# A vision tower: the embedding stage unrolled in a new order, its tokens kept by grid column, ten of its tiles normalised on GpSimd

## The chip, the core and the metric

One core of one Trainium2 chip. The metric is the device time of one launch in microseconds (us); lower is better. TensorE (PE, with its weight loads as PEld), VectorE (DVE), ScalarE (ACT) and GpSimd (POOL) run their own instruction streams in order and meet at semaphores; SyncE (SP) issues the transfers.

## What is computed

64 images of 96x96x3 are cut into 6x6 patches of 16x16x3, so there are 2,304 tokens of 768 numbers. The reference, cut to what matters:

```python
h = patches @ W                       # 768 -> 256
h = h + attention(layernorm(h))       # latent attention, 16 heads, latent width 72, causal in an image
h = h + ffn(layernorm(h))             # quantised gate/up/down, 256 -> 1024 -> 256
# attention: kv = x @ latent_w + latent_b ; q = x @ Wd[head] + Wd_b[head] ; softmax(q kv^T / 4) kv -> out_w
```

Float32 accuracy is kept by splitting operands into a high and a low part and adding three products (high by high, low by high, high by low).

## The kernel before, in words

Three stages, each a block that all engines leave together. The first embeds and normalises the tokens, the second is the attention in 8 groups of 8 images (288 tokens each), the third the feed-forward part.

**The embedding stage** works on 18 tiles of 128 tokens. A block `k` (0 to 2) of 128 image rows of patches is loaded into `xr`, two blocks of which fit; tile `t = 6 * k + w` takes grid column `w` of it. For one tile: GpSimd gathers the 768 numbers of each token into `xo` (L244, two buffers); TensorE turns them in six transposes (L401); ScalarE rounds the result into `xT_hi` (L258) and VectorE takes the rest into `xT_lo` (L306); TensorE embeds with 18 matmuls of 256 columns (L414); ScalarE copies the result to `h` (L266); VectorE takes the statistics (L317, L320), ScalarE the root (L268), VectorE the reciprocal (L322) and the normalised tile `xn` (L326); TensorE turns `xn` in two transposes (L425); ScalarE and VectorE split it into `xnT_hi` (L271) and `xnT_lo` (L330), float16.

`xnT_hi` and `xnT_lo` hold tokens in their natural order, so the 128 tokens of a tile, one of six columns of the grid, are written with a step of six elements (`column`).

The order is one function for all engines, `tower`: in step `t` each engine does its part of tile `t + 1` up to the split, then its part of tile `t` from the embedding to the normalisation, then the last split of tile `t - 1`. Four tiles of each of the first two blocks run in a hardware loop; the others are written out.

**The weights of the attention** come in the same stage. SP issues, in this order: the token weights, the two halves of block 0, block 1, all attention weights (`wd`, `lat`, `out_w`, biases), then block 2, once GpSimd has gathered block 0. From tile 7 on, VectorE takes their largest magnitudes (`ranges`, L340 to L370), which gives scales that are powers of two, and in the last tiles ScalarE and VectorE split the scaled `wd` into `wq_hi` and `wq_lo` (L285, L387, read with a step of 288 bytes, in two halves of 1152 numbers a partition) and `lat` into two parts.

**The attention stage** makes for each group 9 chunks of queries (`q_chunk`, L627: six matmuls of 288 columns each, moving operand `xnT_hi` or `xnT_lo`) and one chunk of keys, the tenth. ScalarE rounds each query chunk into `qp` (L797), VectorE takes the rest (L904). After a group's keys TensorE goes on to the output projection (L717), with the scores of a later group (L652) put between its matmuls; those need the queries, moved by a transfer and tiled by VectorE (L918, `qt_memory`). ScalarE writes the projected output to `outT` (L889), reading PSUM with a step of 24 bytes.

Of the kernel before, what the change touches and what calls it, by code (L numbers as in the profile page):

```python
# [5 lines left out]
ALU = mybir.AluOpType  # L6
ACT = mybir.ActivationFunctionType
AX = mybir.AxisListType
# [6 lines left out]
P = 128  # L15
# [45 lines left out]
def vit_tower(nc, x, consts, tok_w, lat_w, lat_b, wd_w, wd_b, out_w, out_b, w_gate, w_up, w_down, out):  # L61
# [3 lines left out]
    with ExitStack() as whole:  # L65
# [15 lines left out]
        xnT_hi = sb("xnT_hi", [P, KC, TOKENS], F16)  # L81
        xnT_lo = sb("xnT_lo", [P, KC, TOKENS], F16)
# [29 lines left out]
        with ExitStack() as one:  # L112
# [9 lines left out]
            most = sb("most", [P, 4], F32, one)  # L122
# [13 lines left out]
            x_in = [sem("x_in0"), sem("x_in1")]  # L136
            x_half_in = sem("x_half_in")
            x_ordered = sem("x_ordered")
            x_half_ordered = sem("x_half_ordered")
# [24 lines left out]
            def plain(dve):  # L164


                dve.wait_ge(memsets, 3)

            block = one.enter_context(nc.Block())

            def tower(eng, first, step, weights=None):


                first()
                for k in range(BLOCKS - 1):
                    for w in range(2):
                        step(k, w, w, k > 0 or w > 0, True, True)
                        if k == BLOCKS - 2 and weights:
                            weights(w)
                    with eng.Fori(1, GRID // 2) as pair:  # L180
                        for u in range(2):
                            step(k, 2 * pair + u, u, True, True, True)
                for w in range(GRID):
                    step(BLOCKS - 1, w, w % 2, True, True, w < GRID - 1)
                    if weights:
                        weights(2 + w)
                step(BLOCKS - 1, GRID, 0, True, False, False)

            def since(t, n):

                return not isinstance(t, int) or t >= n

            def column(xnT, k, w):

                if isinstance(w, int) and w == 0:
                    k, w = k - 1, GRID
                view = xnT[:, :, k * P * GRID:(k + 1) * P * GRID].rearrange("p c (t w) -> p c t w", w=GRID)
                return view[:, :, :, bass.ds(w - 1, 1)].rearrange("p c t o -> p c (t o)")

            @block.sync  # L200
            def _(sp):
                for k in range(BLOCKS):
                    if k == 0:
                        sp.dma_start(tokw[:, :, :], tok_w.rearrange("(c p) n -> p c n", p=P)).then_inc(tokw_in, 16)

                        sp.dma_start(xr[:, 0, 0:HALF, :, :].rearrange("p a w r -> p (a w r)"),
                                     x_rows[0:P, 0:HALF * GRID * RUN]).then_inc(x_half_in, 16)
                        sp.dma_start(xr[:, 0, HALF:PATCH, :, :].rearrange("p a w r -> p (a w r)"),
                                     x_rows[0:P, HALF * GRID * RUN:PATCH * GRID * RUN]).then_inc(x_in[0], 16)
                        continue  # L210
                    if k == 2:

# [10 lines left out]
                    if k >= 2:  # L223
                        sp.wait_ge(x_ordered, GRID * (k - 1))
                    sp.dma_start(xr[:, k % 2, :, :, :].rearrange("p a w r -> p (a w r)"),
                                 x_rows[k * P:(k + 1) * P, :]).then_inc(x_in[k % 2], 16)

            @block.gpsimd
            def _(pool):

                for t in range(TILES):
                    k, w = divmod(t, GRID)
                    if t == 0:
# [6 lines left out]
                        continue  # L240
                    pool.wait_ge(x_in[k % 2], 16 * (k // 2 + 1))
                    if t >= 2:
                        pool.wait_ge(x_transposed, t - 1)
                    pool.tensor_scalar(xo[:, t % 2, :].rearrange("p (a r) -> p a r", r=RUN), xr[:, k % 2, :, w, :],  # L244
                                       1.0, None, ALU.mult).then_inc(x_ordered, 1)

            @block.scalar
            def _(act):
# [3 lines left out]
                nc.scalar.copy(tokw_hi[:, :, :], tokw[:, :, :]).then_inc(tokw_hi_done, 1)  # L252

                def x_high(t, u):
                    act.wait_ge(x_transposed, t + 1)
                    if since(t, 2):
# [3 lines left out]
                def step(k, w, u, has_last, has_tile, has_next):  # L260
                    t = GRID * k + w
                    if has_next:
                        x_high(t + 1, 1 - u)
                    if has_tile:
                        act.wait_ge(embedded, t + 1)
                        nc.scalar.copy(h[:, bass.ds(BLOCKS * w + k, 1), :], ps[:, 4 + u:5 + u, 0:C]).then_inc(h_kept, 1)  # L266
                        act.wait_ge(mv_done, t + 1)
                        nc.scalar.activation(std[:, u:u + 1], mv[:, u, 1:2], ACT.Sqrt, bias=eps[:, 0:1]).then_inc(std_done, 1)  # L268
# [1125 lines left out]
```

## Time and profile before

| | |
|---|---|
| median of 3 runs | 468.76 us (468.42 to 472.08) |
| the profiled execution | 469.41 us, of which the span of the trace is 467.6 us |
| TensorE, matmuls | 340.4 us busy, 73% of the span |
| VectorE | 330.2 us busy, 71% |
| ScalarE | 264.0 us busy, 56% |
| GpSimd | 192.5 us busy, 41% |

The engines' shares are means over three stages with different limits. The embedding stage runs from the start to 100.7 us, the attention to about 357 us, the feed-forward part to the end. A row of a timeline gives the start, the duration, the engine, the line, what is written and from what, and in brackets how long the engine had been idle and what released it; a row that groups a line gives busy us, the mean ns of one instruction, and the idle time before them. Durations contain the time an instruction needs to drain, in which the next may start: the distance between two starts is what the first one costs a full engine.

### The profile page before, as it was taken

How to read it: one execution, taken by the hardware profiler on the slowest of the kernel's cores; microseconds unless marked ns; L12 is line 12 of the kernel's file. 1: busy time of each engine (PE TensorE's matmuls, PEld its weight loads, DVE VectorE, ACT ScalarE, POOL GpSimd, SP SyncE). 2: the span in 40 equal slices, each digit the busy share in tenths (PEclk: the TensorE clock that was granted, in tenths of full speed). 3: DMA queues.
4: the chain of work that ended last, by engine and by line, in shares of the span. 5: the costliest groups of instructions: out<-in, count | busy, mean ns of one | idle time of the engine just before them, and what ended most of it. 6: DMA issues, size and time to landing. Idle time of an engine off the chain costs nothing. (4 is left out here: it accounts for less than half of the span.)

```text
span 467.6 us, 9257 instructions
## 1 busy us (share of the span) xinstructions
PE 340.4 (73%) x3281; PEld 256.2 (55%) x3281; DVE 330.2 (71%) x737; ACT 264.0 (56%) x432; POOL 192.5 (41%) x211
## 2 busy tenths in 40 slices
PE   0887787555849588978697997868866567678784
PEld 0777786534647556757475775735544234344442
DVE  2478788755687596777949777647563789998792
ACT  2355554633548465573636566357613368888795
POOL 1856451020131152340605243082011878888573
PEclk9999998769768689999999997969779599999899
DMA  8943000003122514232241423562300000010001
GB/s 323 292 118 158 2 0 0 1 4 112 52 63 63 167 53 134 84 92 100 78 149 50 145 77 87 192 211 77 110 5 2 0 0 13 22 36 22 25 34 57
DMA packets 33408, 37.57 MB, mean 80 GB/s; under 512 B 7776, under 2 KB 32608, under 8 KB 32864
## 3 DMA queue, kind: packets, MB, share of 16 engines
q1 hardware_dynamic: 33088, 37.05, 24.9%
q8 instruction: 19, 0.31, 0.3%
q10 hardware_dynamic: 288, 0.10, 0.2%
q14 instruction: 13, 0.11, 0.1%
HBM read 13.55 MB, written 2.36 MB: 34 GB/s over the span
## 5 line engine op out<-in xcount | busy, mean ns | idle before, releaser
L1062 POOL TENSOR_TENSOR e<-s,top 128x64 f32<-128x64 f32 (+4 forms) x40 | 22.1, 584 | 115.1 <-DVE top L947 115.1
L797 ACT ACTIVATE qp<-ps,qbias 128x288 f16<-128x288 f32 x72 | 35.9, 502 | 27.1 <-PE ps L627 26.5
L717 PE MATMUL ps<-z_hi,ow_hi 128*128 128x288 f16 x144 | 44.4, 308 | 5.9 <-DVE z_lo L996 4.3
L627 PE MATMUL ps<-xnT_hi,wq_hi 128*128 128x288 f16 (+1 forms) x144 | 44.4, 309 | 4.2 <-PEq L112 2.4
L244 POOL TENSOR_SCALAR xo<-xr 128x768 f32<-128x768 f32 x17 | 36.1, 2129 | 27.6 <-PE ps L401 27.6
L652 PE MATMUL ps<-kst,qt_memory 72*128 72x8 f16 (+3 forms) x768 | 33.0, 174 | 19.4 <-DVE qt_memory L918 19.4
L904 DVE SCALAR_TENSOR_TENSOR qp<-ps,qbias,qp 128x288 f16<-128x288 f32 x72 | 35.6, 502 | 13.0 <-ACT qp L797 12.6
L627 PE MATMUL ps<-xnT_lo,wq_hi 128*128 128x288 f16 (+1 forms) x144 | 44.3, 308 | 0.0
L717 PE MATMUL ps<-z_lo,ow_hi 128*128 128x288 f16 x144 | 44.2, 307 | 0.0
L717 PE MATMUL ps<-z_hi,ow_lo 128*128 128x288 f16 x144 | 44.1, 307 | 0.0
L627 PE MATMUL ps<-xnT_hi,wq_lo 128*128 128x288 f16 (+1 forms) x144 | 44.1, 307 | 0.0
L819 ACT COPY y<-ps 72x512 f32<-72x512 f32 x64 | 36.4, 577 | 12.8 <-PE ps L691 12.4
L689 PE MATMUL ps<-aT,v 108*72 108x512 f16 x64 | 26.6, 420 | 23.0 <-DVE aT L963 16.2
L652 PEld LDWEIGHTS ps<-kst,qt_memory 72*128 72x128 f16 x768 | 29.5, 99 | 23.8 <-issue 17.6
L414 PE MATMUL ps<-tokw_hi,xT_hi 128*128 128x256 f32 x108 | 33.7, 312 | 11.2 <-DVE xT_lo L306 11.2
L1231 POOL TENSOR_TENSOR square<-relu 128x1024 f32<-128x1024 f32 x18 | 34.1, 1893 | 18.7 <-ACT relu L1262 16.8
L889 ACT ACTIVATE outT<-ps,obias,out_scale 128x288 f32<-128x288 f32 (+1 forms) x16 | 9.4, 589 | 49.4 <-PE ps L717 49.4
L1066 POOL TENSOR_TENSOR z_lo<-z,z_hi 128x1728 f16<-128x1728 f32 (+1 forms) x8 | 26.3, 3291 | 24.9 <-DVE z_hi L993 24.9
L918 DVE COPY qt_memory<-qT_memory 72x1024 f16<-72x1024 f16 x64 | 22.2, 417 | 19.5 <-DMA qT_memory<-qp 19.5
L1072 POOL TENSOR_TENSOR a<-e,rtotal 128x64 f32<-128x64 f32 (+4 forms) x40 | 23.8, 627 | 27.2 <-DVE rtotal L959 27.2
L993 DVE CAST z_hi<-z 128x864 f16<-128x864 f32 x24 | 32.9, 1385 | 2.2 <-DMA z<-y 2.2
L414 PE MATMUL ps<-tokw_hi,xT_lo 128*128 128x256 f32 x108 | 32.0, 296 | 0.0
(166 smaller groups left out, 998.5 us busy)
## 6 DMA issues: line engine op xcount, KB each, us to landing
qT_memory<-qp SPq DMA_DIRECT2D x72, 144.0 KB
z<-y SPq DMA_DIRECT2D x72, 144.0 KB
xr<-in_x_dram SPq DMA_DIRECT2D x2, 2304.0 KB, 11.7
xr<-in_x_dram SPq DMA_DIRECT2D x2, 1152.0 KB, 8.6
out_dram<-h SPq DMA_DIRECT2D x18, 128.0 KB, 1.7
wd<-in_L_attn_Wd_w_dram SPq DMA_DIRECT2D x2, 576.0 KB
z<-in_L_attn_out_w_dram SPq DMA_DIRECT2D x9, 128.0 KB
qT_memory<-in_L_ffn_w_gate_dram SPq DMA_DIRECT2D x1, 1024.0 KB, 5.3
```

What stands on the lines that cost most here:

```text
L244: pool.tensor_scalar(xo[:, t % 2, :].rearrange("p (a r) -> p a r", r=RUN), xr[:, k % 2, :, w, :], 1.0, None, ALU.mult).then_inc(x_ordered, 1)
L414: mm = pe.matmul(ps[:, 4 + u, 0:C], a[:, u, c, :], wt[:, c, :], start=(c == 0 and n == 0), stop=(c == FC - 1 and n == 2))
L627: mm = pe.matmul(ps[0:m, Q_BANKS[c % 3], 0:GT], w, xt[:, kc, bass.ds(g * GT, GT)], start=(n == 0), stop=(n == 3 * KC - 1))
L652: mm = pe.matmul(dst, rows, keys, start=(part == 0), stop=(part == 2))
L689: pe.matmul(ps[0:L, Y_BANKS[b], :].rearrange("p (h j t) -> p j h t", j=NJ, t=T8), v[:, i, :], aT[:, n, b * NJ * P:(b + 1) * NJ * P], start ...
L717: mm = pe.matmul(ps[:, m, 0:GT], w[:, c, m * P:(m + 1) * P], zz[:, c, :], start=(n == 0), stop=(n == 3 * LC - 1))
L797: nc.scalar.activation(qp[:, c, 0, :], ps[:, Q_BANKS[c % 3], 0:GT], ACT.Identity, bias=qbias[:, c:c + 1]).then_inc(q_hi, 1)
L819: nc.scalar.copy(y[:, :, i * TOK:i * TOK + NJ * T8], ps[0:L, Y_BANKS[i % 2], :].rearrange("p (h t) -> p h t", h=H)).then_inc(y_kept, 1)
L904: dve.scalar_tensor_tensor(out=qp[:, c, 1, :], in0=ps[:, Q_BANKS[c % 3], 0:GT], scalar=qbias[:, c:c + 1], in1=qp[:, c, 0, :], op0=ALU.add, ...
L993: dve.tensor_copy(z_hi[:, part, :], z[:, part, :]).then_inc(z_hi_done, 1)
L1066: pool.tensor_tensor(z_lo[:, z_dve(g):LC, :], z[:, z_dve(g):LC, :], z_hi[:, z_dve(g):LC, :], ALU.subtract).then_inc(z_lo_pool, 1)
L1231: pool.tensor_tensor(square[:, s % 2, :], relu[:, s % 2, :], relu[:, s % 2, :], ALU.mult).then_inc(square_done, 1)
```

## The change

All of it but the last hunks is in the embedding stage.

- `tower` and its loops are gone; every engine runs over `STEPS`, 21 steps written out. In step `s` TensorE embeds tile `s`, turns `xo` of tile `s + 2`, and turns `xn` of tile `s - 2`. ScalarE copies `h` of tile `s - 1`, rounds tile `s + 1`, takes the root of `s - 1`, and rounds `xnT_hi` of `s - 3`. VectorE follows in the same pattern. GpSimd gathers tile `s + 3`.
- The transposes of tile 0 start on the first half of block 0.
- Tiles 8 to 17 are normalised by GpSimd behind its gather, tiles 0 to 7 by VectorE as before.
- The magnitudes are taken in steps 8 to 12 and 14, `out_w` in two parts; `wd` is split in four parts instead of two, in steps 15 to 18.
- `xnT_hi` and `xnT_lo` hold tokens by grid column, so a tile's writes are contiguous. A group's 288 tokens are then six pieces of 48. The query matmuls take them in that order, and ScalarE and VectorE put the queries back in the natural order as they read PSUM (step 192 bytes). For the keys the moving operand itself is read in the natural order (step 768 bytes).
- On SP the sequence of transfers stays as it was; each block of x has a semaphore of its own.

```diff
-        xnT_hi = sb("xnT_hi", [P, KC, TOKENS], F16)
-        xnT_lo = sb("xnT_lo", [P, KC, TOKENS], F16)
+        xnT_hi = sb("xnT_hi", [P, KC, GRID, BLOCKS * P], F16)
+        xnT_lo = sb("xnT_lo", [P, KC, GRID, BLOCKS * P], F16)
...
+            def kept(xnT, t):
+                k, w = divmod(t, GRID)
+                return xnT[:, :, w, k * P:(k + 1) * P]
...
+                for t in range(3):
+                    reorder(t)
+                for s in STEPS:
+                    if tile_in(s + 3):
+                        reorder(s + 3)
+                    t = s - 1
+                    if tile_in(t) and t >= DVE_NORMS:
+                        u = t % 2
+                        pool.wait_ge(rstd_done, t + 1)
+                        pool.wait_ge(xn_transposed, t - 1)
+                        pool.tensor_scalar(xn[:, u, :], tile_of(t), mv[:, u, 0:1], rstd[:, u:u + 1], ALU.subtract, ALU.mult).then_inc(normed, 1)
...
+                x_low(0)
+                for s in STEPS:
+                    t = s - 1
+                    if tile_in(t):
+                        u = t % 2
+                        dve.wait_ge(h_kept, t + 1)
+                        dve.bn_stats(stats[:, u, :], tile_of(t)).then_inc(stats_done, 1)
+                        dve.wait_ge(stats_done, t + 1)
+                        if t >= 2:
+                            dve.wait_ge(normed, t - 1)
+                        dve.bn_aggr(mv[:, u, :], stats[:, u, :]).then_inc(mv_done, 1)
+                    if tile_in(s + 1):
+                        x_low(s + 1)
+                    if tile_in(t):
+                        dve.wait_ge(std_done, t + 1)
+                        dve.reciprocal(rstd[:, u:u + 1], std[:, u:u + 1]).then_inc(rstd_done, 1)
+                    if tile_in(t) and t < DVE_NORMS:
...
+                    ranges(s)
+                    t = s - 3
+                    if tile_in(t):
+                        dve.wait_ge(xn_hi, t + 1)
+                        dve.tensor_tensor(kept(xnT_lo, t), ps[:, 6 + t % 2, 0:C].rearrange("p (k t) -> p k t", k=KC),
+                                          kept(xnT_hi, t), ALU.subtract).then_inc(xn_split, 1)
+                    if 0 <= s - 15 <= W_PARTS:
+                        weights_low(s - 15)
...
+                    if s == 11:
+                        pe.wait_ge(prep, 10)
+                        pe.wait_ge(xn_split, 9)
+                        pe.transpose(ps[0:3, 6, C:C + P], most[:, 0:3], ident[:, :]).then_inc(most_turned, 1)
...
-                            mm = pe.matmul(ps[0:m, Q_BANKS[c % 3], 0:GT], w, xt[:, kc, bass.ds(g * GT, GT)],
+                            tokens = xt[:, kc, :, bass.ds(g * (GT // GRID), GT // GRID)]
+                            if c == LC:
+                                tokens = tokens.rearrange("p w r -> p r w")
+                            mm = pe.matmul(ps[0:m, Q_BANKS[c % 3], 0:GT], w, tokens,
...
-                        nc.scalar.activation(qp[:, c, 0, :], ps[:, Q_BANKS[c % 3], 0:GT], ACT.Identity, bias=qbias[:, c:c + 1]).then_inc(q_hi, 1)
+                        nc.scalar.activation(qp[:, c, 0, :].rearrange("p (r w) -> p r w", w=GRID), by_row(ps[:, Q_BANKS[c % 3], 0:GT]), ACT.Identity, bias=qbias[:, c:c + 1]).then_inc(q_hi, 1)
```

## Rows read from the trace of the kernel before

**Rows 1.** Busy time by stretch, instructions as x, then clock, DMA share, GB/s
```profile
20.00:40.00 20.00, 17.43 (x140) 16.04 (x139) 15.17 (x32) 12.17 (x23) 11.55 (x6) 1.00 0.63 194
...
80.00:100.00 20.00, 10.18 (x62) 8.90 (x61) 15.19 (x30) 11.45 (x16) 0.00 (x0) 0.79 0.00 1
```

**Rows 2.** Timeline, VectorE and GpSimd, one tile of the loop: start, duration, instruction
```profile
55.09 1.07 DVE L306 TENSOR_TENSOR xT_lo<-ps,xT_hi 128x768 fp32r<-128x768 f32 x1
56.10 0.40 DVE L317 BATCH_NORM_STATS2 stats<-h 128x6 f32 x1
56.60 0.18 DVE L320 BATCH_NORM_AGGREGATE mv<-stats 128x2 f32<-128x6 f32 x1
57.14 0.17 DVE L322 RECIPROCAL rstd<-std 128x1 f32<-128x1 f32 x1 [0.36 <-ACT std L268]
57.34 0.77 DVE L326 TENSOR_SCALAR xn<-h,mv,rstd 128x256 f32 x1
58.19 1.04 DVE L330 TENSOR_TENSOR xnT_lo<-ps,xnT_hi 128x256 f32 x1
58.93 1.08 DVE L306 TENSOR_TENSOR xT_lo<-ps,xT_hi 128x768 fp32r<-128x768 f32 x1
...
55.84 2.13 POOL L244 TENSOR_SCALAR xo<-xr 128x768 f32<-128x768 f32 x1 [3.28 <-PE ps L401]
```

**Rows 3.** Timeline, weight loads of TensorE, one tile that nothing held up
```profile
33.51 0.20 PEld L425 LDWEIGHTS ps<-ident,xn 128*128 128x128 f32 x2 [0.29 <-issue]
33.73 0.64 PEld L401 LDWEIGHTS ps<-ident,xo 128*128 128x128 f32 x6
34.34 0.19 PEld L414 LDWEIGHTS ps<-tokw_hi,xT_hi 128*128 128x128 f32 x1
...
36.12 0.19 PEld L414 LDWEIGHTS ps<-tokw_hi,xT_hi 128*128 128x128 f32 x1
```

**Rows 4.** Groups by line, embedding stage: busy us, mean ns, idle before and releaser
```profile
L330 DVE TENSOR_TENSOR xnT_lo<-ps,xnT_hi 128x256 f16<-128x256 f32 x10 | 10.3, 1027 | 2.2 <-ACT xnT_hi L271 2.1
L271 ACT CAST xnT_hi<-ps 128x256 f16<-128x256 f32 x10 | 10.1, 1014 | 0.1
...
L266 ACT COPY h<-ps 128x256 f32<-128x256 f32 x10 | 3.7, 374 | 4.2 <-PE ps L414 4.0
```

**Rows 5.** Timeline, the weights' preparation on VectorE and ScalarE
```profile
44.69 1.30 DVE L340 TENSOR_REDUCE most<-wd 128x1 f32<-128x1152 f32 x1
...
70.37 2.50 DVE L340 TENSOR_REDUCE most<-z 128x1 f32<-128x2304 f32 x1
...
84.44 2.40 ACT L285 ACTIVATE wq_hi<-wd,shrink 128x1152 f16<-128x1152 f32 x1
...
86.87 2.28 DVE L387 SCALAR_TENSOR_TENSOR wq_lo<-wd,shrink,wq_hi 128x1152 f16<-128x1152 f32 x1 [0.97 <-ACT wq_hi L285]
```

**Rows 6.** Timeline: embeddings 1, 9, 18; first query matmul
```profile
16.41 0.39 PE L414 MATMUL ps<-tokw_hi,xT_hi 128*128 128x256 f32 x1
...
46.98 0.38 PE L414 MATMUL ps<-tokw_hi,xT_hi 128*128 128x256 f32 x1 [1.72 <-DVE xT_lo L306]
...
94.31 0.37 ACT L266 COPY h<-ps 128x256 f32<-128x256 f32 x1 [0.41 <-PE ps L414]
...
100.73 0.40 PE L627 MATMUL ps<-xnT_hi,wq_hi 128*128 128x288 f16 x1 [2.41 <-PEq L112]
```

**Rows 7.** Groups by line, last stage: the normalisation on GpSimd
```profile
L1222 POOL TENSOR_SCALAR xn<-h,mv,rstd 128x256 f32<-128x256 f32 x18 | 21.9, 1220 | 18.2 <-DVE rstd L1336 18.2
```

**Rows 8.** Groups by line and one wait, attention stage from 205 us on
```profile
L904 DVE SCALAR_TENSOR_TENSOR qp<-ps,qbias,qp 128x288 f16<-128x288 f32 x29 | 14.2, 499 | 1.2 <-ACT qp L797 1.1
L797 ACT ACTIVATE qp<-ps,qbias 128x288 f16<-128x288 f32 x28 | 14.1, 503 | 4.4 <-PE ps L627 4.1
...
L889 ACT ACTIVATE outT<-ps,obias,out_scale 128x288 f32 x8 | 4.7, 590 | 27.5 <-PE ps L717 27.5
...
PE ps L652 <- DVE qt_memory L918: 2.8, 3, 1.4
```

More of the change, by code:

```diff
@@ L121, in vit_tower @@
             lat = sb("lat", [P, KC, L], F32, one)
-            most = sb("most", [P, 4], F32, one)
+            most = sb("most", [P, 5], F32, one)
             bias_most = sb("bias_most", [P, 2], F32, one)
@@ L162, in vit_tower @@
             w_split = sem("w_split")
-            def plain(dve):
-                dve.wait_ge(memsets, 3)
             block = one.enter_context(nc.Block())
[L171 to L198, printed above, removed]
+            STEPS = range(TILES + 3)
+            DVE_NORMS = 8
+            W_PARTS = 2 * KC
@@ L200, in _ @@
             @block.sync
             def _(sp):
[L202 to L210, printed above, removed]
+                sp.dma_start(tokw[:, :, :], tok_w.rearrange("(c p) n -> p c n", p=P)).then_inc(tokw_in, 16)
@@ L211, in _ @@
+                for half in range(2):
+                    sp.dma_start(xr[:, 0, half * HALF:(half + 1) * HALF, :, :].rearrange("p a w r -> p (a w r)"),
+                                 x_rows[0:P, half * HALF * GRID * RUN:(half + 1) * HALF * GRID * RUN]).then_inc(x_in[0] if half else x_half_in, 16)
+                for k in range(1, BLOCKS):
                     if k == 2:
+                        sp.wait_ge(x_ordered, GRID)
+                    sp.dma_start(xr[:, k % 2, :, :, :].rearrange("p a w r -> p (a w r)"), x_rows[k * P:(k + 1) * P, :]).then_inc(x_in[k], 16)
+                    if k == 1:
@@ L269, in step @@
-                    if has_last:
-                        act.wait_ge(xn_transposed, t)
-                        nc.scalar.copy(column(xnT_hi, k, w), ps[:, 7 - u, 0:C].rearrange("p (k t) -> p k t", k=KC)).then_inc(xn_hi, 1)
-                act.wait_ge(memsets, 2)
-                def weights(part):
-                    if part < 5:
-                        return
-                    kc = part - 5
-                    act.wait_ge(prep, 14)
-                    if kc == KC:
+                        if t >= 2:
+                            act.wait_ge(rstd_done, t - 1)
@@ L288, in _ @@
-                tower(act, lambda: x_high(0, 0), step, weights)
             @block.vector
@@ L391, in _, with weights_low @@
-                tower(dve, lambda: x_low(0, 0), step, weights)
+                def weights_low(n):
+                    dve.wait_ge(w_hi_done, n + 1)
+                    if n < W_PARTS:
+                        kc, m, src = wd_part(n)
+                        dve.scalar_tensor_tensor(out=wq_lo[:, kc].rearrange("p c l h -> p (c l) h")[:, m, :], in0=src,
+                                                 scalar=shrink[:, 0:1], in1=wq_hi[:, kc].rearrange("p c l h -> p (c l) h")[:, m, :],
+                                                 op0=ALU.mult, op1=ALU.subtract).then_inc(w_split, 1)
+                        return
+                    for k in range(KC):
+                        ins = dve.scalar_tensor_tensor(out=lat_lo[:, k, :].rearrange("p (l c) -> p l c", l=8),
+                                                       in0=lat[:, k, :].rearrange("p (c l) -> p l c", l=8), scalar=shrink[:, 1:2],
+                                                       in1=lat_hi[:, k, :].rearrange("p (l c) -> p l c", l=8),
+                                                       op0=ALU.mult, op1=ALU.subtract)
+                    ins.then_inc(w_split, 1)
@@ L442, in weights @@
+                    if s == 13:
+                        pe.wait_ge(prep, 14)
+                        pe.wait_ge(xn_split, 11)
                         pe.matmul(ps[:, 6, C:C + 3], ones[0:3, :], pow_diag[:, :], start=True, stop=True).then_inc(pow_spread, 1)
-                tower(pe, lambda: None, step, weights)
         with ExitStack() as two:
```

223 lines of the change are left out of this document (106 added, 117 removed).

## The prediction, made before the changed kernel ran

> **What bounds the kernel now.** I read the page first and then the stages one by one, because the change sits almost wholly in the first. The embedding stage lasts until the first query matmul at 100.73 [rows 6]. The table of stretches shows two regimes in it [rows 1]: between 20 and 40 us TensorE is busy 17.43 of 20 at full clock, from 80 to 100 us 10.18 of 20 at a granted clock of 0.79. The timeline of VectorE says why. It runs one tile from 55.09 to 58.93, that is in 3.84 us, hardly without a pause [rows 2], and all tiles of the loops have that distance. TensorE needs less: in a tile that nothing held up the two transposes of `xn` cost 33.73 - 33.51 = 0.22, the six of `xo` 34.34 - 33.73 = 0.61, and the 18 matmuls six intervals, of which five are 36.12 - 34.34 = 1.78, so 2.14; together 2.97 [rows 3]. VectorE sets the pace, and from the ninth tile on the weights' preparation is added to it.
>
> **Contiguous writes.** The split of the normalised tile takes 1.03 on VectorE and 1.01 on ScalarE for 256 numbers, while ScalarE copies 256 contiguous ones from PSUM in 0.37 [rows 4]; what differs is the step of the writes. On VectorE the reading next to it is the statistics of 256 numbers, 0.40 [rows 2]. By distance between starts the split costs 58.93 - 58.19 = 0.74 and the split behind it 56.10 - 55.09 = 1.01 [rows 2]. I take 0.4 for the first and 0.9 for the second: 0.45 less a tile. The bounds are nothing and 0.75.
>
> **The order.** Now VectorE waits for the root within its tile (0.36) [rows 2]; behind the change the low part of the next tile lies there. A tile on VectorE then costs: statistics 0.5, aggregate 0.2, split of `xT` 0.9, reciprocal 0.2, normalisation 0.4 to 0.8, split 0.4; 2.6 to 3.0 for tiles 0 to 7, and 2.2 where GpSimd normalises. TensorE gets each input a step ahead. I take 3.05 a tile, TensorE's 2.97 and a little for handovers; the bounds are 2.97 and 3.4.
>
> **The normalisation on GpSimd** costs it 1.22 [rows 7]. With the gather, 2.13 [rows 2], that is 3.35 a tile, above TensorE's 2.97, but only in steps 9 to 14, since the gathers end three tiles ahead: 6 * 0.38 = 2.3 too much. A gather begun in one step is needed at the end of the next, some 3 us after it is done, which covers it. If that cover were gone it would cost the 2.3. That VectorE's normalisation takes 0.77 here, and ends at 58.11 when the gather ends at 57.97 [rows 2], shows the two engines in each other's way; for such waits I allow 1 us over the stage. The Trainium skill (SBUF — State Buffer, Terms) states that the two share a port pair and that the loser waits for the whole instruction. This row agrees with it, and by it alone eight normalisations on VectorE, each held for up to 2.13, would lose far more than 1 us.
>
> **The weights' preparation** stays on VectorE: two maxima over `wd` at 1.30, one over `out_w` at 2.50 [rows 5], some 2.5 of small steps, in steps 8 to 14. Seven tiles at 2.2 plus 0.4, the normalisation of tile 7, and these 7.6 make 23.4, and TensorE's share is 7 * 3.0 = 21. So VectorE is behind in steps 8 to 11. In step 11 TensorE has a new wait: the transpose of the maxima needs `ranges(11)` and the split of tile 8, the last thing of VectorE's step, and embedding 12 is queued behind it. I take 24 for steps 8 to 14. Then `wd`: each quarter costs 2.40 / 2 on ScalarE and 2.28 / 2 on VectorE [rows 5], which with their 2.2 is 3.4 a step; with 0.7 in two steps TensorE embeds tiles 15 to 17 in 3.4 + 3.4 + 2.2 = 9.0.
>
> **The sum of the stage.** The first embedding is at 16.41 [rows 6] and moves to about 16.2, since half of tile 0 is turned early but gathers come at 2.13 each. Tiles 0 to 7: 8 * 3.05 = 24.4, against 46.98 - 16.41 = 30.57 now. Tiles 8 to 17: 24 + 9.0 + 1 = 34, against 94.21 - 46.98 = 47.2 now (the copy behind the last embedding starts at 94.31, 0.1 after it) [rows 6]. From the last embedding to the first query matmul now 6.5 [rows 6]; the same chain with cheaper splits, the slower GpSimd normalisation and two quarters of `wd` in it, 6.1. Total 16.2 + 24.4 + 34 + 6.1 = 80.7 against 100.73: 20.0 less. A part of it is TensorE's clock, which was 0.79 in the last 20 us, behind its pauses [rows 1], and which should now stay up.
>
> **What it costs later.** Query chunks: ScalarE and VectorE take 0.50 each [rows 8] and will read PSUM with a step of 192 bytes. The nearest row is `outT`, 288 numbers read with a step of 24 bytes in 0.59 with a second operand for the scale [rows 8]; against 0.50 that leaves at most 0.09. I take 0. The upper bound is the strided read of `wd` from SBUF: 1152 numbers in 2.40 and 2.28, less 0.2 to start, is 1.9 and 1.8 ns each [rows 5]; 288 of them are 0.52 to 0.55, plus 0.2, so 0.22 more for each instruction. Keys: the moving operand is read with a step of 768 bytes, six matmuls a group. TensorE takes 256 columns in 0.119 [rows 3], so 288 in about 0.13. No row shows it reading with a step. Bounds: nothing, and 1.8 ns a column, 0.52, so 6 * 0.39 = 2.3 a group. Nearest is what a step did to the other engines, from about 1 ns to 1.8: I take a doubling, 0.8 a group. What lies behind it is the output and the scores, and there TensorE waits for the tiled queries up to 1.4, in three of three groups 2.8 / 3 = 0.9 on average [rows 8]; the delay falls into that wait. I take 1 us over all groups. The Trainium skill (SBUF — State Buffer, Door 1: The DMA port swizzle) speaks against both edits: accesses pay for each new line of 16 bytes in SBUF and of 8 bytes in PSUM. The `wd` rows agree with the first; for the second the `outT` row shows at most 0.09. What it would make of the time is the third rival.
>
> The sum against the profiled execution: 469.4 - 20.0 + 1 = 450.4. It lies 0.65 above the median of the runs, so 449.8; I say 450.
>
> **Rivals.**
> First, the gain is smaller because another engine sets the pace (0.17). GpSimd's normalisation waits for the reciprocal, and the next gather is queued behind it; with VectorE late by 2 us in steps 8 to 14 the cover of 3 us is used up. A step is then 2.13 + 1.22 + 1 of waiting = 4.35, seven of them 30.4 in place of 24. With 3.2 for the first eight tiles (+1.2) the time is 450 + 6.4 + 1.2 = 458. For it speaks that GpSimd is already at 3.35 of 3.0; against it that only six gathers are concerned.
> Second, the keys are read at 1.8 ns a column (0.12): 2.3 less 0.9 of cover is 1.4 in seven groups, 10: 460. The `wd` rows speak for it; against it, TensorE is not one of the engines in them.
> Third, the other side (0.05): every strided read costs 1.8 ns, PSUM too. VectorE is full in the first half of a group; 9 * 0.22 = 2.0 in 8 groups is 16, with the keys 26: 476, slower than before. It decides from 0.13 an instruction on (9 * 8 * 0.13 = 9.4 and the keys' 10 use up the 20). The `outT` row speaks against it.
> Fourth, the change hardly does what it says (0.05): the order has a chain of waits of its own and a tile stays at 3.6, so that 18 * 0.24 = 4.3 are gained: 465. For it: ten tiles were written out already, and the transfers keep their sequence, so neither the unrolling nor the token weights bring anything. Against it, VectorE's own instructions add up to 3.0 at most.
> Fifth, more than forecast (0.06): tiles at 2.97 and no wait in step 11, 3 to 5 us better: 445.
>
> **How the numbers follow.** The forecast has 0.55: 446 to 455, its own range. The first two lie at 458 and 460, the fifth at 445: 444 to 463 leaves out the third and the fourth, and some tails, about 0.15. A change of 1% (4.7 us) is about what a measurement of this kernel can tell from none. Faster than 464: 0.55 + 0.17 + 0.12 + 0.06 = 0.90, less 0.02 for a combination of rivals, 0.88. Within 1%: 0.07. Slower: 0.05.
>
> **What would show it.** Distance between first matmuls of tiles 3 to 7: 3.0 to 3.1; TensorE's clock 1.00 from 15 to 75 us; first query matmul at 81 us; the split on both engines near 0.4; a wait of 1 to 2 us at step 11; query instructions at 0.50 and key matmuls at twice the others' distance. Query instructions above 0.6, or TensorE waiting for gathers from tile 11 on, would prove it wrong.

## The result and the profile after

The changed kernel takes 466.51 us (464.15 to 468.56, 13 runs) against 469.09 us for the kernel before; the ratio is 0.9923, 95% interval 0.9897 to 0.995. It is faster by 0.8%. The forecast was 450 us, 4% faster, and its range ended at 463. The traces stand 5.8 us apart (spans of 461.8 and 467.6), more than the medians' 2.6, because the profiled execution of the changed kernel, 464.15 us, is the fastest of its 13.

The page of the changed kernel, its first lines and part 2, in 40 slices of 11.5 us:

```profile
span 461.8 us, 9162 instructions
...
PE 359.7 (78%) x3281; PEld 259.1 (56%) x3281; DVE 314.2 (68%) x731; ACT 255.2 (55%) x434; POOL 206.2 (45%) x221
...
PE   0799795877888897997997979868965666677784
...
PEclk9999999778696899798898897979878599999899
```

Two things are to be seen. TensorE's busy time has grown from 340.4 us to 359.7 with the same 3281 matmuls, so matmuls have become longer. And the clock column shows 0.9 or more in the first seven slices, to 81 us, and less than 0.9 in about two thirds of those that follow until 350 us, the attention stage.

The three stages, by the first query matmul and the first sum of the last stage (VectorE, 128x512):

```profile
83.14 0.40 PE L633 MATMUL ps<-xnT_hi,wq_hi 128*128 128x288 f16 x1 [1.99 <-PEq L112]
...
351.48 0.69 DVE L1326 TENSOR_TENSOR h<-h,ps 128x512 f32<-128x512 f32 x1 [4.19 <-PE ps L1205]
```

and the same sum in the kernel before:

```profile
357.30 0.69 DVE L1320 TENSOR_TENSOR h<-h,ps 128x512 f32<-128x512 f32 x1 [4.19 <-PE ps L1199]
```

| stage | before | after | difference |
|---|---|---|---|
| embedding, to the first query matmul | 100.73 [rows 6] | 83.14 | -17.6 |
| attention | 256.6 | 268.3 | +11.8 |
| feed-forward, to the end of the span | 110.3 | 110.3 | 0.0 |

So the embedding stage gave nearly what was forecast, and two thirds of it went again in a stage of which the change touched only how tokens are read. One trace gives a stage to within a few us only: the kernel before's embedding code ends at 100.73 here and at 101.65 and 103.63 in the traces of runs 8 and 4, and that of the changed kernel, unaltered, between 83.14 and 84.50 here and in those of runs 1, 2, 3, 10 and 11.

**The embedding stage.** One tile of VectorE, behind those of [rows 2]:

```profile
32.80 0.43 DVE L368 BATCH_NORM_STATS2 stats<-h 128x6 f32<-128x256 f32 x1
...
33.88 0.96 DVE L301 TENSOR_TENSOR xT_lo<-ps,xT_hi 128x768 fp32r<-128x768 f32 x1 [0.44 <-ACT xT_hi L254]
...
34.94 0.43 DVE L382 TENSOR_SCALAR xn<-h,mv,rstd 128x256 f32<-128x256 f32 x1
35.29 0.41 DVE L387 TENSOR_TENSOR xnT_lo<-ps,xnT_hi 128x256 f16<-128x256 f32 x1
35.81 0.43 DVE L368 BATCH_NORM_STATS2 stats<-h 128x6 f32<-128x256 f32 x1
...
33.09 2.13 POOL L226 TENSOR_SCALAR xo<-xr 128x768 f32<-128x768 f32 x1 [0.89 <-PE ps L404]
```

The tile takes 3.01 (32.80 to 35.81), the split of the normalised tile 0.41 where it was 1.04, and VectorE now waits 0.44 for ScalarE: TensorE sets the pace. The copies of `h` on ScalarE mark the ends of the embeddings (0.1 before each):

```profile
20.44 0.37 ACT L261 COPY h<-ps 128x256 f32<-128x256 f32 x1 [3.04 <-PE ps L419]
...
41.45 0.37 ACT L261 COPY h<-ps 128x256 f32<-128x256 f32 x1 [1.11 <-PE ps L419]
...
53.59 0.37 ACT L261 COPY h<-ps 128x256 f32<-128x256 f32 x1
...
59.38 0.37 ACT L261 COPY h<-ps 128x256 f32<-128x256 f32 x1 [1.56 <-PE ps L419]
...
76.62 0.36 ACT L261 COPY h<-ps 128x256 f32<-128x256 f32 x1
```

Between tiles 11 and 12 there are 5.8 us instead of 3.0. That is the new wait of step 11, in the table of waits from 10 to 84 us (engine and line, whom it waited for, us in total, times, longest):

```profile
POOL xo L226 <- PE ps L404: 9.5, 10, 2.3
...
PE ps L439 <- DVE xnT_lo L387: 2.5, 1, 2.5
```

L439 is the transpose of the maxima, which waits for VectorE's last work of the step. Behind the first two tiles GpSimd's gathers waited for TensorE and not the reverse. TensorE did wait for GpSimd's other work: its last two pairs of transposes of `xn` waited 2.2 and 3.2 us for the normalisation, which had itself waited for VectorE's reciprocal.

**The attention stage.** The stretches between the keys of full groups, first the kernel before, then the changed one (columns as in [rows 1]):

```profile
178.97:206.13 27.16, 22.41 (x282) 17.38 (x282) 20.65 (x51) 14.99 (x31) 9.30 (x12) 1.00 0.33 99
206.13:233.53 27.40, 22.36 (x282) 17.36 (x282) 20.59 (x50) 14.99 (x31) 9.24 (x12) 1.00 0.32 98
```

```profile
192.15:222.68 30.53, 27.21 (x283) 19.00 (x282) 20.59 (x49) 15.09 (x30) 9.24 (x11) 0.89 0.31 89
222.68:253.36 30.68, 27.37 (x284) 19.05 (x282) 20.58 (x49) 15.09 (x30) 9.25 (x11) 0.89 0.28 87
```

27.2 and 27.4 us before, 30.5 and 30.7 after, and TensorE's mean granted clock fell from 1.00 to 0.89. TensorE is busy 4.9 us longer in a group and idle 1.6 us less. The busy time of VectorE and ScalarE has not moved (20.6 and 15.0 us a group). The keys' matmuls, in the kernel before and in the changed one:

```profile
109.52 0.29 PE L627 MATMUL ps<-xnT_hi,lat_hi 128*72 128x288 f16 x1
109.64 0.29 PE L627 MATMUL ps<-xnT_lo,lat_hi 128*72 128x288 f16 x1
```

```profile
91.97 0.66 PE L633 MATMUL ps<-xnT_hi,lat_lo 128*72 128x288 f16 x1
92.45 0.66 PE L633 MATMUL ps<-xnT_hi,lat_hi 128*72 128x288 f16 x1
```

0.12 us from start to start before, 0.48 after: 1.7 ns a column, and that with a granted clock of 1.00 at both places. The reads of PSUM with a step cost nothing:

```profile
L803 ACT ACTIVATE qp<-ps,qbias 128x288 f16<-128x288 f32 x72 | 36.0, 503 | 27.4 <-PE ps L633 27.0
...
L910 DVE SCALAR_TENSOR_TENSOR qp<-ps,qbias,qp 128x288 f16<-128x288 f32 x72 | 35.9, 502 | 13.3 <-ACT qp L803 12.9
```

503 and 502 ns, against 503 and 499 in [rows 8].

### The profile page after: what moved, and what is told of

It reads as the page before. It is cut to its first block and busy times, and to the rows that moved or that the text cites. A ratio compares the mean times of both kernels' runs of the same rounds, so it can differ in the third digit from the quotient of the medians.

```text
span 461.8 us, 9162 instructions
## 1 busy us (share of the span) xinstructions
PE 359.7 (78%) x3281; PEld 259.1 (56%) x3281; DVE 314.2 (68%) x731; ACT 255.2 (55%) x434; POOL 206.2 (45%) x221
## 5 line engine op out<-in xcount | busy, mean ns | idle before, releaser
L803 ACT ACTIVATE qp<-ps,qbias 128x288 f16<-128x288 f32 x72 | 36.0, 503 | 27.4 <-PE ps L633 27.0
L723 PE MATMUL ps<-z_hi,ow_hi 128*128 128x288 f16 x144 | 46.9, 326 | 4.8 <-DVE z_lo L1002 4.8
L633 PE MATMUL ps<-xnT_hi,wq_hi 128*128 128x288 f16 (+1 forms) x144 | 45.5, 316 | 3.7 <-PEq L112 2.0
L723 PE MATMUL ps<-z_lo,ow_hi 128*128 128x288 f16 x144 | 46.8, 325 | 0.0
L723 PE MATMUL ps<-z_hi,ow_lo 128*128 128x288 f16 x144 | 46.5, 323 | 0.0
L910 DVE SCALAR_TENSOR_TENSOR qp<-ps,qbias,qp 128x288 f16<-128x288 f32 x72 | 35.9, 502 | 13.3 <-ACT qp L803 12.9
L695 PE MATMUL ps<-aT,v 108*72 108x512 f16 x64 | 27.9, 439 | 21.8 <-DVE aT L969 14.7
L969 DVE COPY aT<-ps 108x1024 f16<-108x1024 f16 x24 | 16.4, 684 | 35.2 <-PE ps L677 35.1
L1072 POOL TENSOR_TENSOR z_lo<-z,z_hi 128x1728 f16<-128x1728 f32 (+1 forms) x8 | 27.2, 3402 | 21.6 <-DVE z_hi L999 21.6
L999 DVE CAST z_hi<-z 128x864 f16<-128x864 f32 x24 | 30.7, 1294 | 3.6 <-DMA z<-y 3.6
L1172 PE MATMUL ps<-wuT,xqT 128*128 128x512 bf16 x72 | 19.2, 390 | 17.6 <-DVE act_h L1310 17.6
## 6 DMA issues: line engine op xcount, KB each, us to landing
xr<-in_x_dram SPq DMA_DIRECT2D x2, 2304.0 KB, 11.8
```

The costliest lines, as they stand in the source:

```text
L633: mm = pe.matmul(ps[0:m, Q_BANKS[c % 3], 0:GT], w, tokens, start=(n == 0), stop=(n == 3 * KC - 1))
L695: pe.matmul(ps[0:L, Y_BANKS[b], :].rearrange("p (h j t) -> p j h t", j=NJ, t=T8), v[:, i, :], aT[:, n, b * NJ * P:(b + 1) * NJ * P], start ...
L723: mm = pe.matmul(ps[:, m, 0:GT], w[:, c, m * P:(m + 1) * P], zz[:, c, :], start=(n == 0), stop=(n == 3 * LC - 1))
L803: nc.scalar.activation(qp[:, c, 0, :].rearrange("p (r w) -> p r w", w=GRID), by_row(ps[:, Q_BANKS[c % 3], 0:GT]), ACT.Identity, bias=qbias ...
L910: dve.scalar_tensor_tensor(out=qp[:, c, 1, :].rearrange("p (r w) -> p r w", w=GRID), in0=by_row(ps[:, Q_BANKS[c % 3], 0:GT]), scalar=qbias ...
L999: dve.tensor_copy(z_hi[:, part, :], z[:, part, :]).then_inc(z_hi_done, 1)
```

## The experiments

The theory after this reading: the keys' matmuls, six a group, cost four times as much because their moving operand is read with a step of 768 bytes, and that is the whole loss of the attention stage. Rivals: the attention stage depends on when it starts; reads of PSUM; a clock that falls for another reason.

**1. The keys in contiguous pieces.** The reordering of the moving operand taken out, nothing put in its place.

```diff
                             tokens = xt[:, kc, :, bass.ds(g * (GT // GRID), GT // GRID)]
-                            if c == LC:
-                                tokens = tokens.rearrange("p w r -> p r w")
```

> The changed kernel, but the keys' matmuls take their moving operand in the six contiguous pieces, as the query matmuls do; the keys of an image then stand in another order, which changes what is computed. Theory (the read with a step of 768 bytes is what the attention stage pays): the keys' six matmuls fall from 0.485 to 0.12 us each, the distance between the keys of two full groups from 30.6 to about 27.4 us, TensorE's clock in those groups is 1.00 again, and the time is 466.5 - 12 = 452 to 456 us. Rival (the attention stage lost because it starts earlier, or because ScalarE and VectorE read PSUM with a step): groups stay at 30 us and the time at 464 to 467 us.

447.71 us, ratio to the kernel before on that chip 0.9506 (0.944 to 0.9572). That is better than expected: some 19 us less than the changed kernel, where the stage had lost 12. The stage starts at 84.14 us, early as in the changed kernel, and the queries are still read from PSUM with a step, so both forms of the rival fall. Run 10 below, on another chip, puts the gain at 15.8.

**2. The keys put in order from PSUM.** The same, and the keys' order restored where ScalarE and VectorE read them, as the change itself does for the queries.

```diff
-                        nc.scalar.activation(kst[:, :, 0:2, :], ps[0:L, ...]....to_broadcast([L, G, 2, TOK]), ...)
+                        for part in range(2):
+                            ins = nc.scalar.activation(key_rows(kst[:, :, part, :]), key_psum(ps[0:L, Q_BANKS[c % 3], 0:GT]), ...)
...
-                        dve.scalar_tensor_tensor(out=kst[:, :, 2, :], in0=ps[0:L, ...].rearrange("p (i t) -> p i t", i=G),
+                        dve.scalar_tensor_tensor(out=key_rows(kst[:, :, 2, :]), in0=key_psum(ps[0:L, Q_BANKS[c % 3], 0:GT]),
...
+            def key_psum(q):
+                return q.rearrange("p (w i t) -> p i t w", w=GRID, i=G)
```

> The keys' matmuls read contiguous pieces, and ScalarE (two instructions of 288 numbers in place of one of 576) and VectorE put the keys into the natural order while they read PSUM; the reference is computed. Theory: as without the reordering, plus about 0.3 us a group on ScalarE that lies beside the output projection: 452 to 457 us, about 3% under the kernel before. Rival: reads of PSUM with a step cost 1.7 ns a number as those of SBUF do, the instructions take 0.75 us each, and the time is 5 us above the run without the reordering.

447.69 us, ratio 0.9497 (0.9438 to 0.9557). Its groups and the two instructions of ScalarE:

```profile
188.81:215.74 26.93, 23.62 (x284) 18.53 (x283) 20.59 (x49) 15.12 (x32) 9.23 (x11) 0.94 0.32 99
...
241.38:268.13 26.75, 22.36 (x282) 17.36 (x282) 20.59 (x50) 15.14 (x32) 9.23 (x12) 1.00 0.32 99
...
92.13 0.89 ACT L812 ACTIVATE kst<-ps,kbias 72x288 f16<-72x288 f32 x2 [0.23 <-PE ps L637]
```

26.9 and 26.8 us a group, and two instructions in 0.89 where one took 0.74. So reading PSUM with a step of 192 bytes cost neither engine anything, and 0.15 us more on ScalarE buys back what the slow reads had cost.

**3. Four times the keys' matmuls.** The kernel of run 2, with the six contiguous matmuls run four times, so that TensorE is kept as long as by the six slow ones, at full rate.

```diff
-                    n = 0
-                    for kc in range(KC):
-                        for high_w, xt in (...):
+                    for n in range(3 * KC if c < LC else 4 * 3 * KC):
+                            n %= 3 * KC
+                            kc = n // 3
```

> The kernel with contiguous keys, but their six matmuls run four times over (24 * 0.122 = 2.9 us, as long as the six slow ones of the changed kernel took, 2.9 us). It separates the time of the slow reads from the granted clock, which in the changed kernel halves for 3 us behind the keys and for 3 us more behind a later pause. If the clock falls because the array is fed slowly: clock 1.00 here, groups of about 28.3 to 29 us, 458 to 461 us. If it is only a matter of 2.2 us more work and another phase: clock near 0.89 and 30.6 us a group as in the changed kernel, 464 to 467 us.

460.81 us, ratio 0.9763 (0.9705 to 0.982), at the edge of the first expectation; but the clock was not 1.00:

```profile
194.13:223.03 28.90, 25.59 (x302) 20.18 (x301) 20.59 (x49) 15.22 (x31) 9.24 (x11) 0.94 0.28 86
223.03:252.21 29.18, 25.87 (x302) 20.64 (x301) 20.50 (x49) 15.13 (x32) 9.24 (x11) 0.94 0.31 95
252.21:282.74 30.53, 27.22 (x302) 21.25 (x301) 20.59 (x49) 15.22 (x32) 9.24 (x11) 0.89 0.29 90
```

Against run 2, on the same chip, the same time on TensorE at full rate costs 460.81 - 447.69 = 13.1 us. The rest up to the changed kernel, by the ratios 0.9923 - 0.9763 = 1.6% or 7.5 us, belongs to the slow reads alone; by run 11 below (0.9899) it is 6.4. The ratios come from different chips and each is known to about half a per cent, so this rest is rough. The expectation held in its order, and its reason only in part: even here the clock fell in places (0.94, 0.94 and 0.89), if less than to 0.89 in every group.

**4. The kernel before with the step.** Its keys read from its own tokens with a step of 768 bytes.

```diff
+                            tokens = xt[:, kc, :].rearrange("p (w r) -> p w r", w=GRID)[:, :, bass.ds(g * (GT // GRID), GT // GRID)].rearrange("p w r -> p r w")
```

> The kernel before with one edit: the keys' matmuls read the moving operand with a step of 768 bytes (six pieces seen by row), which takes other tokens for the keys and changes what is computed. Theory: 0.485 us a matmul, groups of 30 to 31 us in place of 27.4, about 12 to 16 us slower than the kernel before: 481 to 485 us. Rival (the loss needs the new embedding stage): within 3 us of the kernel before.

486.42 us, ratio 1.0283 (1.0214 to 1.0352), 13 to 14 us above the kernel before and just above the 481 to 485 expected. Its full groups are as in the changed kernel, 30.7 us at a mean clock of 0.89 (212.08 to 242.79 and 242.79 to 273.50). The loss needs no new embedding stage.

**5. The order alone.** The new order with the old layout; the attention stage as before.

```diff
             def kept(xnT, t):
                 k, w = divmod(t, GRID)
-                return xnT[:, :, w, k * P:(k + 1) * P]
+                return xnT[:, :, k * P * GRID:(k + 1) * P * GRID].rearrange("p c (t w) -> p c t w", w=GRID)[:, :, :, w]
```

> The new order of the embedding stage with the tokens kept in their natural order (writes with a step of six elements, the attention stage as in the kernel before). Theory: the splits of the normalised tile cost 1.03 us again, VectorE needs about 3.35 a tile with its normalisation and 2.6 to 2.9 without; tiles 2 to 7 stand 3.35 to 3.5 us apart, the first query matmul comes at 86 to 88 us, groups are 27.4 us, and the time is 453 to 456 us. So the order brings most of the gain and the layout 3 to 5 us. Rival (the layout brings the gain): within 5 us of the kernel before.

456.26 us, ratio 0.9731 (0.9655 to 0.9808), first query matmul at 87.83. The total is as expected to 0.3 us, the tile is not:

```profile
33.43 0.96 DVE L301 TENSOR_TENSOR xT_lo<-ps,xT_hi 128x768 fp32r<-128x768 f32 x1 [0.29 <-ACT xT_hi L254]
...
34.85 1.02 DVE L387 TENSOR_TENSOR xnT_lo<-ps,xnT_hi 128x256 f16<-128x256 f32 x1
35.59 0.37 DVE L368 BATCH_NORM_STATS2 stats<-h 128x6 f32<-128x256 f32 x1
...
36.47 0.96 DVE L301 TENSOR_TENSOR xT_lo<-ps,xT_hi 128x768 fp32r<-128x768 f32 x1 [0.29 <-ACT xT_hi L254]
```

It is 3.04 long (33.43 to 36.47), TensorE's pace, with the dear split in it: between starts it costs VectorE 0.74, not the 1.02 of its row, and VectorE still waits 0.29. The layout helps in this order only from tile 8 on, where VectorE is behind.

**6. The layout alone.** The kernel before with the tokens by grid column, and queries and keys put in order as in run 2.

```diff
-                view = xnT[:, :, k * P * GRID:(k + 1) * P * GRID].rearrange("p c (t w) -> p c t w", w=GRID)
-                return view[:, :, :, bass.ds(w - 1, 1)].rearrange("p c t o -> p c (t o)")
+                return xnT[:, :, bass.ds(w - 1, 1), k * P:(k + 1) * P].rearrange("p c o t -> p c (o t)")
```

> The kernel before with the tokens kept by grid column, queries and keys put in order where PSUM is read, and the old order with its loops. Theory: the split costs 0.4 instead of 0.74 to VectorE and the split behind it 0.9 instead of 1.0, so a tile falls from 3.84 to about 3.4 us and the first query matmul from 100.7 to about 93 us; groups stay at 27.4; 460 to 463 us. Rival (in the old order the wait for the root and the transposes set the pace, not VectorE's busy time): tiles stay above 3.7 us and the time within 3 us of the kernel before.

459.2 us, ratio 0.9719 (0.9609 to 0.9829), first query matmul at 92.19. With the old order the layout takes 8.5 us off the stage, the order with the old layout 12.9, both together 17.4 (run 2, 83.31): the gains don't add, as they would if both take off the same VectorE time. The ratios of runs 5 and 6, 0.9731 and 0.9719, can't be told apart, so that the order brings more than the layout rests on one trace each.

**7. All tiles normalised on VectorE.** `DVE_NORMS = 18` in the kernel of run 2.

> The kernel with contiguous keys, but all 18 tiles normalised on VectorE, none on GpSimd. Theory: 0.43 us more on VectorE in ten steps, of which those of steps 9 to 12 and 15 to 17, where VectorE is behind, count: 2.5 to 3.5 us later at the first query matmul, less up to 1 us that GpSimd's 1.22 us costs at the end and in the wait of step 11; 449 to 451 us against 447.7. Rival (GpSimd in the way of VectorE costs more than it takes off): equal or faster.

451.62 us, ratio 0.9591 (0.9516 to 0.9665). The interval meets that of run 2, so the total decides nothing. The trace has the first query matmul at 84.18. Run 2 has it at 83.31 and run 10, the same kernel, at 84.50. So no worth of the ten normalisations on GpSimd is shown, and the 2.5 to 3.5 us expected aren't seen.

**8. What a step costs TensorE.** Matmuls of 288 float16 columns put ahead of the attention stage of the kernel before, with their results unread; each set has another read pattern. The numbers in the edit are matmuls a set; a step of `n` elements is `2 * n` bytes.

```diff
+                    reads = [(24, x1[:, 0:GT])]
+                    reads += [(12, x1[:, 0:GT * n].rearrange("p (t n) -> p t n", n=n)[:, :, 0]) for n in (2, 4, 6, 8)]
+                    reads += [(12, x1[:, 0:GT])]
+                    reads += [(12, pieces(e)) for e in (1, 2, 4, 8, 16)]
+                    reads += [(12, x1[:, 0:GT])]
```

> The kernel before with matmuls of 288 columns put ahead of the first query matmul, into a PSUM bank that nobody reads, each group with another way of reading the moving operand (float16): 24 and then 12 contiguous; 12 each with a step of 4, 8, 12 and 16 bytes; 12 contiguous; 12 each with single elements, pieces of 2, 4, 8 and 16 elements that lie 768 bytes apart; 12 contiguous. Theory (each new line of memory costs about 1.7 ns, however many bytes are taken from it): steps of 4 and 8 bytes cost 0.12 to 0.24 us a matmul, 16 bytes and the single elements 0.48, pieces of 2 half of it, pieces of 4 a quarter, 8 and 16 nothing. Rival (any step above one element costs the same): all steps at 0.48, pieces in proportion to their number. The time is some 30 us above the kernel before.

The time (505.37 us in one run) says little; the distances between starts, read from the timeline set by set, are the result:

```
read of the moving operand          us a matmul   granted clock
contiguous, at first                    0.24          0.50
step of 4 bytes                         0.127         1.00
step of 8 bytes                         0.255         1.00
step of 12 bytes                        0.38          1.00
step of 16 bytes                        0.507         1.00, then 0.50
contiguous                              0.24          0.50
single elements 768 bytes apart         0.487         0.50
pieces of 2, 768 bytes apart            0.247         0.50
pieces of 4                             0.125         1.00
pieces of 8, of 16                      0.122         1.00
```

Stretches inside the sets, in the order of the table (from the step of 4 bytes to the pieces of 4 and more); PE's busy time, its matmuls in the stretch and the clock are what matters:

```profile
107.00:108.50 1.50, 1.50 (x14) 1.13 (x13) 0.00 (x0) 0.00 (x0) 0.00 (x0) 1.00 0.00 0
109.00:111.50 2.50, 2.50 (x12) 1.10 (x11) 0.00 (x0) 0.00 (x0) 0.00 (x0) 1.00 0.00 0
112.50:116.00 3.50, 3.50 (x11) 1.10 (x10) 0.00 (x0) 0.00 (x0) 0.00 (x0) 1.00 0.00 0
117.50:122.00 4.50, 4.50 (x11) 1.08 (x9) 0.00 (x0) 0.00 (x0) 0.00 (x0) 0.50 0.00 0
122.50:125.00 2.50, 2.50 (x12) 1.50 (x11) 0.00 (x0) 0.00 (x0) 0.00 (x0) 0.50 0.00 0
125.50:131.00 5.50, 5.50 (x12) 1.36 (x11) 0.00 (x0) 0.00 (x0) 0.00 (x0) 0.50 0.00 0
131.50:134.00 2.50, 2.50 (x12) 1.24 (x10) 0.00 (x0) 0.00 (x0) 0.00 (x0) 0.50 0.00 0
134.50:140.00 5.50, 5.50 (x47) 4.34 (x46) 0.00 (x0) 0.00 (x0) 0.00 (x0) 1.00 0.00 0
```

The cost grows with the step, 0.127 us for each 4 bytes, up to 16; 768 bytes cost about what 16 do. The price of a slow read is the same at both clocks: 0.507 on either side of the fall in the set of 16 bytes, and for 768 bytes 0.487 at 0.50 here and 0.485 at 1.00 in the changed kernel. The theory's 0.48 for single elements holds, its "0.12 to 0.24" for 4 and 8 bytes too, and the other side (any step costs the same) falls. For pieces of 2 the low clock hides what they cost at full clock: contiguous columns take 0.24 there as well. And the granted clock fell to one half shortly after 117.0, with TensorE never idle since 101.65. Since its rise near 107 it had done the sets of 4, 8 and 12 bytes and 0.9 us of that of 16. It came back only at 134.2, among pieces of 4. TensorE's busy share was full on both sides of the fall, so that share doesn't show the trouble. This is one execution.

**9. The whole first tile.** In the changed kernel the first embedding ran at 0.213 us a matmul, where that of the kernel before ran at 0.119. Here the early half of tile 0 is undone on TensorE (the kernel of run 2 otherwise).

```diff
                         if c == 0 and t == 0:
                             pe.wait_ge(x_half_ordered, 1)
-                        elif c == (FC // 2 if t == 0 else 0):
+                        if c == 0:
```

> The kernel with contiguous keys, but TensorE waits for the whole gathered tile 0 before its first transpose, as in the kernel before, in place of turning its first half 2.6 us earlier. Theory: in the changed kernel the first embedding ran at 0.213 us a matmul (4.0 us in all) because TensorE's early transposes lay between pauses, while in the kernel before it ran at 0.119; with the transposes in one row it runs fast again and everything behind it comes 1.5 to 2 us earlier. Rival (it is the place of the second tile's transposes ahead of the first embedding that matters): the first embedding stays at 0.213, and the time is equal or 0.3 us later.

```profile
17.26 0.41 PE L419 MATMUL ps<-tokw_lo,xT_hi 128*128 128x256 f32 x1
17.47 0.41 PE L419 MATMUL ps<-tokw_hi,xT_hi 128*128 128x256 f32 x1
```

Still 0.21 a matmul, and 449.49 us, ratio 0.9557 (0.9518 to 0.9597), as run 10 on the same chip: the theory falls. The traces of the kernel before's own embedding code show what it is. In run 4 its first embedding runs at 0.213 from 16.80 to 20.21, and in run 8 it changes in its middle:

```profile
17.65 0.41 PE L414 MATMUL ps<-tokw_lo,xT_hi 128*128 128x256 f32 x1
17.87 0.41 PE L414 MATMUL ps<-tokw_hi,xT_hi 128*128 128x256 f32 x1
...
18.39 0.28 PE L414 MATMUL ps<-tokw_hi,xT_hi 128*128 128x256 f32 x1
18.51 0.28 PE L414 MATMUL ps<-tokw_hi,xT_lo 128*128 128x256 f32 x1
```

That is 0.21 and then 0.12 us from start to start, in one embedding. And 0.213 is the distance of the same matmuls where the clock column says 0.50, as in the kernel before:

```profile
90.50:93.80 3.30, 3.30 (x17) 3.30 (x17) 1.75 (x4) 3.13 (x3) 0.00 (x0) 0.50 0.00 0
```

So, by the distances, the first embedding is slow because it runs at the lower clock, with either order of the stage, and what differs between executions is when the clock rises: in run 11, which is the changed kernel unaltered, six of the distances are 0.213 and the rest short, in the trace above sixteen. The column says 1.00 in these first us all the same (16.40 to 18.20 in run 8); so early in a trace the distance of the matmuls is the thing to go by. Why the clock rises at another moment in each execution these runs don't show.

**10 and 11. The two kernels side by side.** The kernel of run 2 and the changed kernel unaltered, on one chip.

> The kernel with contiguous keys once more, on the same chip as the changed kernel and the one above. Theory: 445 to 449 us, ratio to the kernel before 0.945 to 0.955.

> The changed kernel as it stands, on the same chip, so that the price of the keys' step can be read against the run above: 17 to 20 us above it, 0.990 to 0.995 of the kernel before.

450.33 us, ratio 0.9571 (0.9523 to 0.9619), just outside both ranges expected, and 466.17 us, ratio 0.9899 (0.985 to 0.9948). The step of the keys costs 15.8 us here, a little less than the 17 to 20 expected. Between its two profiles the kernel of run 2 differs by 4.5 us in the attention stage alone (251.6 and 256.1 us) with the same instructions; so of a version's last few us nothing should be said from one trace.

## Why the prediction was wrong

**The embedding stage: right in mechanism, 2.4 us too good.** Forecast 80.7 us for the first query matmul, measured 83.14. By terms:

| term | forecast | measured | where from |
|---|---|---|---|
| start of the first embedding | 16.2 | 16.21 | its first matmul |
| tiles 0 to 7 | 24.4 | 25.1 | 41.35 - 16.21; the distance is 3.02, but the first took 4.1 instead of 2.2, at the lower clock |
| tiles 8 to 17 | 34 | 35.2 | 76.52 - 41.35; the wait of step 11 was 2.5, foreseen as 1 to 2, and tiles 15 to 17 took 10.7, foreseen as 9.0 |
| to the first query matmul | 6.1 | 6.6 | 83.14 - 76.52 |

Of the 2.4 us, 1.9 are the first embedding, and there the forecast was out of luck with its row: the kernel before's first embedding ran at 0.119 in the trace that the forecast was read from and at 0.213 in that of run 4. The clock was full from the second embedding to 78 us, as said, but not from 15 us on. That VectorE's sum would fall from 3.84 by the contiguous writes was true and, as run 5 shows, not needed for TensorE's pace.

**GpSimd: the first rival didn't come.** Its gathers waited 9.5 us for TensorE in all and TensorE for none behind the first two tiles. The cover of 3 us was enough. The 1 us allowed for the two engines in each other's way hardly came: the changed kernel's eight normalisations on VectorE took 0.41 to 0.49, and most of them began near the end of a gather (the one at 34.94 above ended at 35.37, the gather at 35.22). What the forecast allowed as the worth of the move isn't seen: run 7 shows none clear of the spread between traces.

**PSUM: right.** Queries at 503 and 502 ns, and the keys of run 2 at 0.89 for two instructions. The `outT` row was the right one to go by, and the price of `wd`'s read from SBUF the wrong one. The third rival, that ScalarE and VectorE would pay 0.22 us an instruction, didn't come. The Trainium skill (SBUF — State Buffer, Door 1: The DMA port swizzle) gives PSUM lines of 8 bytes and says that access which isn't contiguous slows matmuls. ScalarE and VectorE paid nothing here for reading it with a step, and no run has a matmul that writes it with one.

**The keys: this step failed.** The prediction took "a doubling, 0.8 a group", covered by the wait for the tiled queries, 1 us in all. Measured is 0.485 instead of 0.122, four times, 2.2 us a group, and with the clock that came with it 15.8 us in all (runs 10 and 11). The upper bound I had set, 1.8 ns a column, was the value (1.7), and I had set it aside because TensorE was not one of the engines in those rows, and worked with a ratio where the cost is a time. The Trainium skill (SBUF — State Buffer, Door 1: The DMA port swizzle) gives SBUF lines of 16 bytes and a penalty for each access that crosses to a new one. Run 8 agrees in that the price grows up to a step of 16 bytes and not beyond, 0.507 and then 0.487 us at 768. It doesn't agree with the full bandwidth that the same section of the Trainium skill states from two hits a line on: a step of 8 bytes, two columns a line, took 0.255 instead of 0.122.

**What no rival had: the clock.** The second rival took the keys at the measured price, 10 us with their cover, and gave 460. By the stretches above a full group grew by 3.3 us: TensorE's busy time by 4.9 and its idle time by -1.6. Of the 4.9 the keys' six matmuls are 2.2; that leaves 2.7 for the other matmuls, the same as before but slower while the granted clock is at one half. The cover was there. In the two groups of the kernel before TensorE waited

```profile
PE ps L652 <- DVE qt_memory L918: 2.4, 2, 1.4
```

and 0.8 us for VectorE's part of the queries (`qp`, L904), which is the 1.6 a group, and in those of the changed kernel for neither. So the step that was taken at nothing is the clock: the prediction looked for it in the embedding stage only. These are stretches of one group of the changed kernel, a pause and the 3 us behind it, then the keys and the 3 us behind them:

```profile
244.00:246.00 2.00, 0.00 (x0) 0.00 (x0) 2.00 (x3) 0.81 (x2) 0.64 (x1) 1.00 0.00 0
246.00:249.00 3.00, 2.74 (x12) 1.67 (x13) 2.96 (x10) 1.16 (x3) 0.84 (x2) 0.53 0.33 88
...
219.00:222.00 3.00, 3.00 (x17) 1.20 (x16) 0.70 (x2) 1.51 (x3) 1.45 (x4) 1.00 0.40 105
222.00:225.00 3.00, 3.00 (x13) 1.73 (x12) 1.55 (x5) 2.32 (x6) 0.00 (x0) 0.55 0.50 166
```

0.53 behind the pause, 0.55 behind the keys, where the kernel before had 1.00 in the whole group, its own pause included. In run 8 the clock fell among slow reads with TensorE never idle, and in runs 4 and 11 full groups with slow reads again take 30.7 us. Run 3 shows that more work at full rate costs some clock too, so the split is by measurement, not by rule: 13.1 us come with the time on TensorE, and what comes only with the slow reads lies between 3 and 7.5 us, the first if the 15.8 of runs 10 and 11 is taken for the whole, the second by the ratios of the first runs. Why the pause at 244, as long as the one of the kernel before, now costs the clock stays open.

## What to carry to other kernels

When a layout is changed so that its writer becomes contiguous, list every reader and look for a step in the innermost dimension, of TensorE above all: here a moving operand with elements 16 bytes or more apart took four times as long, with a step of 8 bytes twice, pieces of 8 bytes cost next to nothing, and ScalarE and VectorE read PSUM with a step of 192 bytes for free. Put the reordering where the result leaves PSUM, not where the operand enters the array; here that turned 0.8% into 4 to 5%. And bound an unknown price by the rows' time per element, keeping the upper end as a case of full weight until something speaks against it.

## What was not expected of the hardware

- A read step cost TensorE in proportion to its bytes up to 16: 0.127 us for 288 columns at 4 bytes, 0.507 at 16, and no more at 768 (0.487). The price was the same at either granted clock.
- In run 8 the granted clock fell from 1.00 to 0.50 while TensorE was busy without a gap, behind matmuls of 288 columns that took 0.255, 0.38 and 0.507 us.
- The first embedding ran at 0.213 us a matmul in the changed kernel's trace, and with the old order in run 4 too, the distance of the lower clock, although the column of the granted clock says 1.00 there.
- GpSimd's and VectorE's normalisation, at 1.23 and 0.43 us, are far apart, and moving ten of eighteen showed no gain clear of the spread between traces.
